# Graph attention with residual norm on eight cores: weights, node sum, evacuations and compares moved between engines

## The chip, the cores and the metric

The kernel runs on all 8 cores of one Trainium2 chip; each core computes 512 of the 4096 rows of the output, without talking to the others. The time is that of the device, in microseconds, of the slowest core; three runs of the kernel before gave 113.52, 113.74 and 113.76, median 113.74. Five engines work beside each other on a core: TensorE (PE; its weight loads are PEld), VectorE (DVE), ScalarE (ACT), GpSimd (POOL) and SyncE (SP), which here issues transfers only.

## What is computed

```python
ht = (h @ W).reshape(n_nodes, N_HEADS, N_HIDDEN).transpose(1, 0, 2)
src = jnp.einsum('hnd,hd->hn', ht, a[:, :N_HIDDEN, 0])
tgt = jnp.einsum('hnd,hd->hn', ht, a[:, N_HIDDEN:, 0])
e = src[:, :, None] + tgt[:, None, :]
e = jnp.where(e >= 0, e, SLOPE * e)
e = jnp.where(adj_mat[None, :, :] > 0, e, MASK_VAL)
attn = jax.nn.softmax(e, axis=-1)
h_prime = jnp.einsum('hnm,hmd->hnd', attn, ht)
...
x = _layernorm(x + _L0_gnn_ref(x, adj, L0_gnn_W, L0_gnn_a), axis=-1)
```

There are 4096 nodes, 128 features, 4 heads of 32, a slope of 0.01, and an adjacency matrix of int32 with about 16 ones in a row. A row with no edge gets the mean over all nodes; for this a tiny multiple of the sum over all nodes is added to every row.

## The kernel before, in words

The exponential of a leaky sum is a product of one factor of the source and one of the target, in two versions: one for sums above zero, one below. So for each head the kernel needs two masks over (target, own row): is there an edge, and is there an edge with a sum below zero. It multiplies the masks (fp8, as stationary operand) by weighted features, split into three bf16 parts each, so that the products are exact enough.

**Tiles.** The 4096 targets are 32 tiles of 128. Four tiles are a group; a head has 8 groups, the four heads 32 groups (g = 0 to 31). Own rows are 4 blocks (j) of 128.

**Opening.** SyncE loads W, own x, x in four pieces, then the adjacency in 8 chunks (the fifth and later wait for a conversion to free a buffer); ScalarE's queue loads a, broadcast. VectorE forms a's products with W (L424, L426), wsrc and wx. TensorE warms up with 36 matmuls, makes the own scores (L662) and then the projections of the 32 tiles (L680), three tiles to a bank of a ring of three banks. Even fills are copied to features by ScalarE (L359), odd ones by VectorE (L476). GpSimd folds x over the nodes meanwhile (L267, later L293). The largest target score is found through a transpose (L490, L494, L495, L693), and tdiff (L498) goes to ScalarE for the factors et.

**Compares.** For each head and tile, one instruction compares the own scores with the tile's target scores and gives below. ScalarE does 118 of the 128 (L351), VectorE ten (L468), of the first head only.

**Masks.** VectorE converts adjacency chunks to edges (L437), makes kmat from below and edges (L457), and in some groups also jmat, an exclusive or of kmat and edges (L550). kmat has four buffers, jmat two. Without jmat, TensorE multiplies edges by one half of the parts (99 columns) and kmat by both (198 columns), 16 matmuls each (L727); with jmat, kmat and jmat by one half each, 99 columns both. BY_XOR says which groups have jmat: 12.

**Splits.** VectorE weights features by the factors and splits them into three parts, in runs of 8 or 16 tiles; a run is three steps (L522, then L529 twice). BESIDES gives for each group, in order, what VectorE does beside its kmat: "s" a split step, "c" a conversion, "v" a compare.

**Combining.** When a head's sums are done, ScalarE copies them out (L386) and GpSimd joins them (L321 to L326), VectorE takes the reciprocal (L580), and GpSimd adds the head to y (L329, L334). VectorE does this for the last head itself, and the layer norm. The node sum reaches the sums as three bf16 parts through matmuls (L720), made by GpSimd (L306).

## Time and profile before

| | us |
|---|---|
| median of three runs | 113.74 |
| span of the profiled execution, slowest core (6) | 111.4 |
| spans of the eight cores | 109.0 to 111.4 |
| TensorE busy | 84.9 |
| VectorE busy | 91.9 |
| ScalarE busy | 78.3 |
| GpSimd busy | 52.8 |

The span goes from the first to the last instruction of the core; the rest of the device time lies around it. For the profiled execution only the span is given; the median of the runs lies 2.34 us above it. Busy times of an engine don't add up to the span, since an engine waits for others or is waited for at different times.

### The profile page before, as it was taken

How to read it: one execution, taken by the hardware profiler on the slowest of the kernel's cores; microseconds unless marked ns; L12 is line 12 of the kernel's file. 1: busy time of each engine (PE TensorE's matmuls, PEld its weight loads, DVE VectorE, ACT ScalarE, POOL GpSimd, SP SyncE). 2: the span in 40 equal slices, each digit the busy share in tenths (PEclk: the TensorE clock that was granted, in tenths of full speed). 3: DMA queues.
4: the chain of work that ended last, by engine and by line, in shares of the span. 5: the costliest groups of instructions: out<-in, count | busy, mean ns of one | idle time of the engine just before them, and what ended most of it. 6: DMA issues, size and time to landing. Idle time of an engine off the chain costs nothing.

```text
span 111.4 us, 2812 instructions; the slowest of 8 cores (109.0 to 111.4 us)
## 1 busy us (share of the span) xinstructions
PE 84.9 (76%) x1153; PEld 77.7 (70%) x1153; DVE 91.9 (83%) x151; ACT 78.3 (70%) x137; POOL 52.8 (47%) x54
## 2 busy tenths in 40 slices
PE   6704895592919599977899989999999874999400
PEld 6701594591409489867899989999999763899300
DVE  0005249999999999999999999999964999999880
ACT  4000058559859889999999999969999999900021
POOL 4000199500598869991288025029998419303000
PEclk9995569999999999999999999999999999999985
DMA  1999999986972779200000000000000000000003
GB/s 35 74 139 282 350 421 365 329 297 182 362 241 109 238 188 348 81 0 6 0 0 6 0 0 6 0 0 0 6 0 6 0 0 3 6 3 6 0 0 94
DMA packets 3245, 11.65 MB, mean 105 GB/s; under 512 B 288, under 2 KB 1568, under 8 KB 2208
## 3 DMA queue, kind: packets, MB, share of 16 engines
q1 hardware_dynamic: 2816, 11.21, 31.4%
q10 hardware_dynamic: 416, 0.26, 2.7%
q8 instruction: 9, 0.15, 0.5%
q14 instruction: 4, 0.03, 0.1%
HBM read 11.21 MB, written 0.26 MB: 103 GB/s over the span
## 4 chain that ended last, share of the span: by engine, by line
PE 30%; DVE 26%; issue 19%; POOL 10%; DMA 9%; ACT 2%; SPq 1%; DVEq 0%; POOLq 0%
PE acc L727 27%; DMA xT<-x_t 9%; POOL joined L321 8%; DVE kmat L457 5%; DVE own_parts L529 4%; DVE edges L437 3%; DVE jmat L550 3%; PE ring L680 3%; DVE own_below L468 3%; DVE features L476 2%; DVE own_parts L522 2%; DVE joined L605 1%; ACT y L403 1%; POOL own_parts L284 1%; ACT copied L386 1%
## 5 line engine op out<-in xcount | busy, mean ns | idle before, releaser
L351 ACT ACTIVATE xT<-ring,features 128x512 fp8e4<-128x512 f32 x64 | 37.5, 766 | 0.0
L727 PE MATMUL acc<-own_parts,kmat 128*128 128x198 bf16 (+1 forms) x384 | 33.2, 237 | 1.4 <-DVE kmat L457 1.4
L727 PEld LDWEIGHTS acc<-own_parts,kmat 128*128 128x128 fp8e4 x384 | 28.7, 96 | 2.2 <-DVE kmat L457 2.0
L351 ACT ACTIVATE own_below<-ring,features 128x512 fp8e4<-128x512 f32 x32 | 18.8, 850 | 0.0
L529 DVE TENSOR_TENSOR own_parts<-own_parts 128x528 f32<-128x528 f32 (+1 forms) x18 | 17.7, 981 | 0.2 <-POOL own_parts L284 0.2
L727 PE MATMUL acc<-own_parts,edges 128*128 128x99 bf16 x256 | 14.4, 207 | 3.3 <-DVE own_parts L529 2.7
L727 PEld LDWEIGHTS acc<-own_parts,edges 128*128 128x128 fp8e4 x256 | 13.0, 96 | 5.1 <-DVE own_parts L529 3.8
L321 POOL TENSOR_TENSOR joined<-copied 128x264 f32<-128x264 f32 x3 | 10.5, 3496 | 10.3 <-ACT copied L386 10.3
L351 ACT ACTIVATE own_below<-acc,features 128x512 fp8e4<-128x512 f32 x22 | 13.6, 688 | 0.4 <-DVE features L476 0.3
L359 ACT COPY features<-ring 128x396 f32<-128x396 f32 (+1 forms) x6 | 2.8, 470 | 15.3 <-PE ring L680 15.2
L457 DVE SCALAR_TENSOR_TENSOR kmat<-xT,edges 128x512 uint32<-128x512 uint32 (+2 forms) x18 | 13.0, 721 | 0.0
L680 PEld LDWEIGHTS ring<-wx,xT 128*128 128x128 f32 x64 | 9.1, 224 | 4.9 <-DVE features L476 2.9
L680 PE MATMUL ring<-wx,xT 128*128 128x132 f32 x64 | 9.6, 316 | 3.0 <-DVE features L476 2.5
L457 DVE SCALAR_TENSOR_TENSOR kmat<-own_below,edges 128x512 uint32<-128x512 uint32 x16 | 11.6, 722 | 0.0
L437 DVE TENSOR_SCALAR edges<-adj_rows 128x2048 fp8e4<-128x2048 int32 (+1 forms) x9 | 10.2, 1133 | 0.0
L550 DVE TENSOR_TENSOR jmat<-kmat,edges 128x512 uint32<-128x512 uint32 (+2 forms) x14 | 9.6, 688 | 0.3
L727 PE MATMUL acc<-adj_rows,kmat 128*128 128x99 bf16 (+1 forms) x128 | 9.7, 229 | 0.0
L727 PE MATMUL acc<-own_parts,jmat 128*128 128x99 bf16 x128 | 7.5, 208 | 2.1 <-DVE jmat L550 1.9
L727 PEld LDWEIGHTS acc<-adj_rows,kmat 128*128 128x128 fp8e4 x128 | 8.9, 96 | 0.1
L522 DVE TENSOR_TENSOR own_parts<-features,et 128x512 f32<-128x512 f32 (+1 forms) x9 | 8.7, 971 | 0.0
L306 POOL TENSOR_SCALAR mean_parts<-meanw 128x132 bf16<-128x132 f32 x6 | 8.5, 1413 | 0.5
L293 POOL TENSOR_TENSOR xfolded<-xfolded 128x512 f32<-128x512 f32 (+9 forms) x10 | 8.3, 826 | 0.7
(83 smaller groups left out, 103.6 us busy)
## 6 DMA issues: line engine op xcount, KB each, us to landing
adj_rows<-adj_t SPq DMA_DIRECT2D x8, 1024.0 KB, 9.3
xT<-x_t SPq DMA_DIRECT2D x4, 512.0 KB, 11.3
xoT<-x_own_t SPq DMA_DIRECT2D x1, 256.0 KB, 8.3
y<-x_own SPq DMA_DIRECT2D x1, 256.0 KB, 8.0
avec<-a ACTq DMA_DIRECT2D x1, 128.0 KB, 7.9
out<-y SPq DMA_DIRECT2D x1, 128.0 KB, 1.9
out<-y ACTq DMA_DIRECT2D x1, 128.0 KB, 1.9
wraw<-W SPq DMA_DIRECT2D x1, 64.0 KB, 4.1
```

Of the source, the lines that this page charges most:

```text
L293: ins = pool.tensor_tensor(xfolded[:, 0:left], xfolded[:, 0:left], xfolded[:, left:2 * left], ALU.add)
L306: ins = pool.tensor_scalar(both[:, :, z, part, :], meanw[:, :, :], 1.0 if z else -1.0, None, ALU.mult)
L321: link(pool.tensor_tensor(joined[:, :, :, :], part[:, :, :, 0, :], part[:, :, :, 1, :], ALU.add))
L351: nc.scalar.activation(below[g % CSLOTS][:, i * ROWS:(i + 1) * ROWS].bitcast(fp8), srow[h], ACT.Sign, bias=t[:, k % T, h:h + 1], saturate= ...
L437: ins = nc.vector.tensor_scalar(edges[:, k, cols].bitcast(fp8), adj_rows[:, k % ASLOTS, cols], 0.0, EDGE, ALU.is_gt, ALU.mult, saturate=False)
L457: nc.vector.scalar_tensor_tensor(kmat[:, g % KSLOTS, cols].bitcast(u32), below[g % CSLOTS][:, cols].bitcast(u32), BELOW_SHIFT, edges[:, g ...
L468: nc.vector.tensor_scalar(below[k // GT][:, k % GT * ROWS:(k % GT + 1) * ROWS].bitcast(fp8), s_negative[:, :], t[:, k, 0:1], 1.0, ALU.is_l ...
L522: ins = nc.vector.tensor_tensor(sides[:, :, :, 0, 0:D], h1[:, tiles, h, 0:D].unsqueeze(2).broadcast_to([P, end - first, 2, D]), et[:, tile ...
L529: ins = nc.vector.tensor_tensor(sides[:, :, :, part, :], sides[:, :, :, part - 1, :], upper[:, :, :, part - 1, :, 1], ALU.subtract)
L550: nc.vector.tensor_tensor(jmat[:, xor_before[g] % JSLOTS, cols].bitcast(u32), kmat[:, g % KSLOTS, cols].bitcast(u32), edges[:, g % G, cols ...
L680: last = nc.tensor.matmul(ring[:, p % RING, (z - first) * WIDE:(z - first + 1) * WIDE], xT[:, z * P:(z + 1) * P], wx[:, :], start=True, st ...
L727: return nc.tensor.matmul(sums(h, j)[:, of], masks[:, cols].bitcast(fp8), parts16[h % VSLOTS][:, b * GT + i, 1::2][:, of], start=b == 0 an ...
```

## The change

The host now packs W, W transposed and a into one array, which ScalarE's queue loads; a's products are one matmul with a masked a. x comes in five pieces, alternately on ScalarE's and SyncE's queue. ScalarE alone copies the projections out. The features get a column of ones, written once by GpSimd, so that the split steps cover the factors too. The node sum is made by TensorE from the projected features, 32 matmuls against a matrix of ones: 8 before the maximum's transpose, 4 behind it, 8 before the first group and 4 in each of groups 1 to 3. The mean is added to each joined head by one instruction. Two score rows are filled in groups 2 and 3. VectorE does the first 16 compares of head 0 and eight of head 3, for which it negates that head's scores ("n"); the first conversion stands behind tdiff and the second behind the first kmat. jmat is made right behind kmat, in 14 groups. The third head's reciprocal, product and sum into y are VectorE's, at the end. Own x and the result are laid out by partition.

```diff
-    XCOLS = N // XCH
+    X_CUTS = (0, 512, 1024, 2048, 3072, 4096)
...
-    BY_XOR = ((0,), (0,), (0, 0, 1, 1), (1,))
-    BESIDES = {0: "", 1: "scs", 2: "scs", 3: "scsv", 4: "scs", 5: "scsv", 6: "scs", 7: ""}
-    BESIDES.update({g: "s" for g in range(G, ALLG)})
...
-    READ_AT, INVERT_AT = (7, 6, 5), (6, 6, 6)
...
-    EARLY = {0: 1, 2: 1, 4: 2, 6: 2, 8: 1}
-    BY_VECTOR_EARLY, BY_VECTOR_LATE = (3, 4, 9, 10, 15, 16, 21, 22), (27, 31)
+    BY_XOR = ((0,), (0, 0, 0, 1), (0, 0, 1, 1), (1,))
+    BESIDES = {0: "css", 1: "sc", 2: "css", 3: "sc", 4: "css", 5: "sc", 6: "sss", 7: "ss", 10: "sn"}
+    BESIDES.update({g: "s" for g in range(8, ALLG) if g not in BESIDES})
+    BESIDES.update({16: "sv", 17: "sv", 18: "sv", 19: "sv", 20: "sv", 21: "sv", 22: "sv", 23: "sv"})
+    BY_VECTOR_EARLY = tuple(range(16))
+    VECTOR_GROUPS = tuple(range(24, 32))
+    BY_VECTOR_LATE = tuple(g * GT + GT - 1 for g in VECTOR_GROUPS)
...
+    BEFORE_TMAX, BEFORE_TCOL, BEFORE_TDIFF = 12, 14, 16
+    ES_AT, MEAN_READ_AT = 6, 13
+    READ_AT = (7, 6, 5)
+    INVERT_AT = (20, 27)
+    BEFORE_EXP = 3
+    EARLY = {7: 1, 9: 1}
+    MEAN_PIECES = (8, 12, 20)
...
+    eng.dma_start(xT[:, X_CUTS[i]:X_CUTS[i + 1]], x_t[:, X_CUTS[i]:X_CUTS[i + 1]]).then_inc(x_in[i], 16)
...
-    sp.dma_start(wraw[:, :], W).then_inc(w_in, 16)
     sp.dma_start(xoT[:, :], x_own_t).then_inc(xo_in, 16)
-    for i in range(XCH):
-        sp.dma_start(xT[:, i * XCOLS:(i + 1) * XCOLS],
-                     x_t[:, i * XCOLS:(i + 1) * XCOLS]).then_inc(x_in[i], 16)
+    for i in range(1, XCH, 2):
+        load_x(sp, i)
...
+    link(pool.memset(head_mask[:, :], 1.0))
...
+    link(pool.memset(features[:, :, :, S - 1], 1.0))
...
-    for i in range(1, XCH):
...
-        ins = pool.tensor_tensor(xfolded[:, :], before, xT[:, i * XCOLS:(i + 1) * XCOLS], ALU.add)
...
-        ins = pool.tensor_tensor(xfolded[:, 0:left], xfolded[:, 0:left], xfolded[:, left:2 * left], ALU.add)
...
-            ins = pool.tensor_scalar(both[:, :, z, part, :], meanw[:, :, :], 1.0 if z else -1.0, None, ALU.mult)
...
+        pool.wait_ge(joined_used, h + 1)
+        pool.tensor_tensor(heads[:, :, h, :], heads[:, :, h, :],
+                           meanw[:, h, :].unsqueeze(1).broadcast_to([P, NT, K]), ALU.add).then_inc(heads_ready, 1)
...
+    join(0)
+    for h in range(1, H - 1):
+        join(h)
+        add_head(h - 1)
...
+    act.dma_start(wts[:, :], weights).then_inc(w_in, 16)
+    for i in range(0, XCH, 2):
+        load_x(act, i)
...
-            act.wait_ge(proj_filled, p + 1)
-            first, end = fill_tiles(p)
-            act.copy(features[:, first:end, :].rearrange("p t c -> p (t c)"),
-                     ring[:, p % RING, 0:(end - first) * WIDE]).then_inc(proj_read_act, 1)
+        act.wait_ge(proj_filled, p + 1)
+        first, end = fill_tiles(p)
+        act.copy(features[:, first:end, :, 0:K].rearrange("p t h k -> p (t h) k"),
+                 ring[:, p % RING, 0:(end - first) * WIDE].rearrange("p (c k) -> p c k", k=K)).then_inc(
+            proj_read, 1)
...
-    dve.wait_ge(a_in, 16)
-    link(nc.vector.tensor_tensor(wprod[:, :, :, :], w3.unsqueeze(2).broadcast_to([P, H, 2, D]),
-                                 avec[:, :, :, :], ALU.mult))
-    link(nc.vector.tensor_reduce(wa[:, :, :].rearrange("p k h -> p h k"), wprod[:, :, :, :], AX.X, ALU.add))
...
+    nc.vector.tensor_tensor(amask[:, :, :], a_cols.unsqueeze(2).broadcast_to([P, 2, H]),
+                            head_mask[:, :].unsqueeze(1).broadcast_to([P, 2, H]),
+                            ALU.mult).then_inc(amask_ready, 1)
+    nc.vector.tensor_copy(wx[:, :, 1:K], w_by_head)
+    dve.wait_ge(wa_filled, 1)
+    nc.vector.tensor_copy(wsrc[:, 0, :], wa_place[:, 0, 0:1].broadcast_to([P, P])).then_inc(wsrc_ready, 1)
+    nc.vector.tensor_copy(wx[:, :, 0], wa_place[:, 1, :]).then_inc(wx_ready, 1)
...
+    def negate(h):
+        dve.wait_ge(srow_filled, h + 1)
+        if h:
+            dve.wait_ge(below_by_vector, len(BY_VECTOR_EARLY))
+        nc.vector.tensor_scalar(s_negative[:, :], srow[h], -1.0, None, ALU.mult).then_inc(scores_copied, 1)
...
-        if p % 2:
-            dve.wait_ge(proj_filled, p + 1)
-            first, end = fill_tiles(p)
-            nc.vector.tensor_copy(features[:, first:end, :].rearrange("p t c -> p (t c)"),
-                                  ring[:, p % RING, 0:(end - first) * WIDE]).then_inc(proj_read_dve, 1)
-            for k in range(first, end):
...
-    convert(0)
...
+    negate(0)
+    for k in BY_VECTOR_EARLY[:BEFORE_TMAX]:
+        compare(k)
+    dve.wait_ge(proj_read, FILLS)
     nc.vector.tensor_reduce(tmax[:, :], t.rearrange("p t h -> p h t"), AX.X, ALU.max).then_inc(tmax_ready, 1)
-    make_k(0)
...
+    for k in BY_VECTOR_EARLY[BEFORE_TMAX:BEFORE_TCOL]:
+        compare(k)
     dve.wait_ge(tmax_filled, 1)
-    link(nc.vector.tensor_reduce(tcol[:, :], tmax_place, AX.X, ALU.max))
-    nc.vector.tensor_scalar(tdiag[:, :], ident[0:H, 0:H], tcol[:, :], None, ALU.mult).then_inc(tdiag_ready, 1)
-    convert(1, 0)
+    nc.vector.tensor_reduce(tcol[:, :], tmax_place, AX.X, ALU.max).then_inc(tcol_ready, 1)
+    for k in BY_VECTOR_EARLY[BEFORE_TCOL:BEFORE_TDIFF]:
+        compare(k)
     dve.wait_ge(tall_filled, 1)
     nc.vector.tensor_copy(tall[:, :], tall_place).then_inc(tall_copied, 1)
-    convert(1, 1)
+    for k in BY_VECTOR_EARLY[BEFORE_TDIFF:]:
+        compare(k)
+    convert(0)
     dve.wait_ge(et_ready, 1)
...
+            ins = nc.vector.tensor_tensor(sides[:, :, :, 0, :],
...
     split_step()
+    make_k(0)
+    convert(1)
...
             make_k(g)
+        if by_xor(g):
+            make_j(g)
...
+                negate(H - 1)
...
-        if by_xor(g):
-            make_j(g)
-        if h and b == INVERT_AT[h - 1]:
-            dve.wait_ge(joined_used, h)
-            nc.vector.reciprocal(rden[:, :, h - 1:h], heads[:, :, h - 1, D:K]).then_inc(rden_ready, 1)
+        if g in INVERT_AT:
+            h = INVERT_AT.index(g)
+            dve.wait_ge(heads_ready, h + 1)
+            nc.vector.reciprocal(rden[:, :, h], heads[:, :, h, D]).then_inc(rden_ready, 1)
     dve.wait_ge(group_summed, max(ALLG - KSLOTS, xor_groups[-1 - JSLOTS] + 1))
         make_j_piece(ALLG - 1, first, end)
-    dve.wait_ge(heads_added, H - 1)
+    near = heads[:, :, H - 2, 0:D]
+    y_near = y[:, :, F - 2 * D:F - D]
+    dve.wait_ge(heads_ready, H - 1)
+    link(nc.vector.reciprocal(rden[:, :, H - 2], heads[:, :, H - 2, D]))
+    link(nc.vector.tensor_tensor(near, near, rden[:, :, H - 2].unsqueeze(2).broadcast_to([P, NT, D]), ALU.mult))
+    link(nc.vector.tensor_tensor(y_near, y_near, near, ALU.add))
+    dve.wait_ge(heads_added, H - 2)
     for j in range(NT):
...
+    dve.wait_ge(mean_read, 1)
+    for i in banks:
+        after(i)
+        step(i, nc.vector.tensor_tensor(last_head[:, rows[i], :], last_head[:, rows[i], :],
+                                        meanw[:, H - 1, :].unsqueeze(1).broadcast_to([P, JB, K]), ALU.add))
...
+    def sum_nodes(count):
+        for _ in range(count):
+            z = summed_tiles.pop(0)
+            pe.wait_ge(proj_read, z // PER + 1)
+            last = nc.tensor.matmul(mean_place.rearrange("p (h k) -> p h k", h=H), onesf[:, :],
+                                    features[:, z, :, 1:S], start=z == 0, stop=z == T - 1)
...
+    pe.wait_ge(amask_ready, 1)
+    nc.tensor.matmul(wa_place.rearrange("p e h -> p (e h)"), w_t, amask[:, :, :].rearrange("p e h -> p (e h)"),
+                     start=True, stop=True).then_inc(wa_filled, 1)
...
+    sum_nodes(MEAN_PIECES[0])
     pe.wait_ge(tmax_ready, 1)
     nc.tensor.transpose(tmax_place, tmax[:, :], ident[:, :]).then_inc(tmax_filled, 1)
-    pe.wait_ge(tdiag_ready, 1)
-    nc.tensor.matmul(tall_place, onesf[:, :], tdiag[:, :], start=True, stop=True).then_inc(tall_filled, 1)
-    for h in range(1, H):
-        fill_was_read(pe, FILLS - RING + (h - 1 - FILLS) % RING)
-        fill_srow(h)
+    sum_nodes(MEAN_PIECES[1] - MEAN_PIECES[0])
+    pe.wait_ge(tcol_ready, 1)
+    nc.tensor.matmul(tall_place, tcol[:, :].broadcast_to([H, P]), ident[0:H, 0:H],
+                     start=True, stop=True).then_inc(tall_filled, 1)
+    fill_srow(1)
+    sum_nodes(MEAN_PIECES[2] - MEAN_PIECES[1])
     for g in range(ALLG):
                 pe.wait_ge(scores_copied, 1)
+                pe.wait_ge(mean_read, 1)
             if h >= 2:
                 pe.wait_ge(sums_copied, h - 1)
-        if g == MEAN_AT:
-            pe.wait_ge(xsum_ready, 1)
-            nc.tensor.matmul(mean_place, xfolded[:, 0:1], wx[:, :], start=True, stop=True).then_inc(mean_filled, 1)
-        for j in range(NT if b == MEAN_FROM else 0):
-            if h == 0 and j == 0:
-                pe.wait_ge(mean_split, 1)
-            if j % JB == 0:
-                first = h % 2 * NT + j
-                nc.tensor.matmul(places[:, first:first + JB, 0:2 * KP], ones[:, :],
-                                 mean_parts[:, h, :].unsqueeze(1).broadcast_to([P, JB, 2 * KP]),
-                                 start=False, stop=False, skip_group_check=True)
+        if g in (2, 3):
+            fill_srow(g)
+        if 0 < g and summed_tiles:
+            sum_nodes(min(4, len(summed_tiles)))
```

On TensorE, ahead of the first group, the order before is (acc, ring and small are places in PSUM):

```order
L680 MATMUL ring<-wx,xT 128x132 x32
L687 MATMUL small<-wsrc,xoT 128x4 x4
L691 MATMUL small<-ident,tmax 4x128
L693 MATMUL small<-tdiag,onesf 128x4
L662 MATMUL ring<-xoT,wsrc 128x512 x3
L727 MATMUL acc<-own_parts,edges 128x99 x16
```

And in the changed kernel:

```order
L639 MATMUL ring<-wx,xT 128x132 x32
L646 MATMUL small<-wsrc,xoT 128x4 x4
L617 MATMUL acc<-features,onesf 128x132 x8
L652 MATMUL small<-ident,tmax 4x128
L617 MATMUL acc<-features,onesf 128x132 x4
L655 MATMUL small<-ident,tcol 128x4
L609 MATMUL ring<-xoT,wsrc 128x512
L617 MATMUL acc<-features,onesf 128x132 x8
L679 MATMUL acc<-own_parts,edges 128x99 x16
```

Twelve sums over nodes stand ahead of the small product from which tdiff comes, and two score rows have moved behind.

On VectorE, in groups 18 and 19 (head 2), before:

```order
L457 SCALAR_TENSOR_TENSOR kmat<-own_below,edges 128x512
L529 TENSOR_TENSOR adj_rows<-adj_rows 128x32x33
L550 TENSOR_TENSOR jmat<-kmat,edges 128x512
L457 SCALAR_TENSOR_TENSOR kmat<-own_below,edges 128x512
L529 TENSOR_TENSOR adj_rows<-adj_rows 128x32x33
L550 TENSOR_TENSOR jmat<-kmat,edges 128x512
```

In the changed kernel:

```order
L401 SCALAR_TENSOR_TENSOR kmat<-own_below,edges 128x512
L482 TENSOR_TENSOR jmat<-kmat,edges 128x512
L459 TENSOR_TENSOR own_parts<-features,et 128x32x33
L420 TENSOR_SCALAR xT<-s_negative,features 128x512
L401 SCALAR_TENSOR_TENSOR kmat<-own_below,edges 128x512
L482 TENSOR_TENSOR jmat<-kmat,edges 128x512
L464 TENSOR_TENSOR own_parts<-own_parts 128x32x33
L420 TENSOR_SCALAR xT<-s_negative,features 128x512
```

jmat stands right behind its kmat, and each group has a compare for head 3 more.

On VectorE, between the last jmat and the last reduction, before:

```order
L550 TENSOR_TENSOR jmat<-kmat,edges 128x128
L592 BN_STATS stats<-y 128x6 x4
L605 TENSOR_REDUCE joined<-acc 128x132 x2
```

In the changed kernel:

```order
L482 TENSOR_TENSOR jmat<-kmat,edges 128x128
L529 RECIPROCAL rden<-heads 128x4
L530 TENSOR_TENSOR heads<-heads,rden 128x4x32
L531 TENSOR_TENSOR y<-y,heads 128x4x32
L534 BN_STATS stats<-y 128x6 x4
L546 TENSOR_REDUCE joined<-acc 128x132 x2
```

Three instructions for the third head have come between jmat and the statistics.

## Rows read from the trace of the kernel before

**Rows 1.** Busy time, share of the span and instructions, from the page.

```profile
PE 84.9 (76%) x1153; PEld 77.7 (70%) x1153; DVE 91.9 (83%) x151; ACT 78.3 (70%) x137; POOL 52.8 (47%) x54
```

**Rows 2.** Timeline of VectorE, opening: start, duration, line, operation, tiles [idle before].

```profile
15.96 2.98 DVE L468 TENSOR_SCALAR own_below<-s_negative,features 128x512 fp8e4<-128x512 f32 x2
...
28.10 0.36 DVE L498 TENSOR_TENSOR tdiff<-features,small 128x128 f32<-128x128 f32 x1
...
29.06 0.68 DVE L522 TENSOR_TENSOR own_parts<-features,et 128x512 f32<-128x512 f32 x1
...
30.00 1.80 DVE L529 TENSOR_TENSOR own_parts<-own_parts 128x528 f32<-128x528 f32 x1 [0.18 <-POOL own_parts L284]
```

**Rows 3.** Timeline of TensorE, projections and own scores.

```profile
12.34 5.89 PE L680 MATMUL ring<-wx,xT 128*128 128x132 f32 x36 [0.44 <-DMA xT<-x_t]
...
22.37 2.12 PE L680 MATMUL ring<-wx,xT 128*128 128x132 f32 x16 [1.27 <-DVE features L476]
24.32 0.95 PE L687 MATMUL small<-wsrc,xoT 128*128 128x4 f32 x8
```

**Rows 4.** TensorE's waits: total us, times, longest.

```profile
PE ring L680 <- DVE features L476: 2.5, 2, 1.3
PE acc L727 <- DVE jmat L550: 2.3, 3, 1.2
```

**Rows 5.** Timeline of VectorE, main part: compare, kmat; conversion, split; split, jmat.

```profile
42.49 0.51 DVE L468 TENSOR_SCALAR own_below<-s_negative,features 128x512 fp8e4<-128x512 f32 x1
42.92 0.68 DVE L457 SCALAR_TENSOR_TENSOR kmat<-own_below,edges 128x512 uint32<-128x512 uint32 x1
...
51.24 1.22 DVE L437 TENSOR_SCALAR edges<-adj_rows 128x2048 fp8e4<-128x2048 int32 x1
52.37 0.70 DVE L529 TENSOR_TENSOR own_parts<-own_parts 128x528 f32<-128x528 f32 x1
...
72.45 1.25 DVE L529 TENSOR_TENSOR adj_rows<-adj_rows 128x1056 f32<-128x1056 f32 x1
73.62 0.68 DVE L550 TENSOR_TENSOR jmat<-kmat,edges 128x512 uint32<-128x512 uint32 x1
```

**Rows 6.** Chain that ended last: start, us, what.

```profile
53.77 10.32 PE acc L727 x144
...
95.52 6.92 PE acc L727 x144
```

**Rows 7.** Timeline of VectorE beside GpSimd's joins.

```profile
57.80 1.19 DVE L457 SCALAR_TENSOR_TENSOR kmat<-xT,edges 128x512 uint32<-128x512 uint32 x1
...
85.14 0.18 DVE L580 RECIPROCAL rden<-heads 128x4 f32<-128x4 f32 x1 [2.59 <-POOL heads L326]
```

**Rows 8.** Timeline of GpSimd, joins of heads 0 and 1.

```profile
56.60 0.71 POOL L321 TENSOR_TENSOR joined<-copied 128x264 f32<-128x264 f32 x1 [0.29 <-ACT copied L386]
...
59.55 1.33 POOL L326 TENSOR_TENSOR heads<-joined 128x132 f32<-128x132 f32 x1
...
74.58 8.49 POOL L321 TENSOR_TENSOR joined<-copied 128x264 f32<-128x264 f32 x1 [6.11 <-ACT copied L386]
```

**Rows 9.** Timeline of VectorE, tail.

```profile
103.19 0.73 DVE L592 BATCH_NORM_STATS2 stats<-y 128x6 f32<-128x96 f32 x4
104.24 1.05 DVE L605 TENSOR_REDUCE joined<-acc 128x132 f32<-128x396 f32 x2 [0.32 <-PE acc L727]
```

**Rows 10.** Stretches: us, busy (instructions) of each engine, TensorE clock, DMA share, GB/s.

```profile
5.00:10.00 5.00, 0.19 (x2) 0.18 (x2) 1.37 (x6) 0.00 (x0) 0.00 (x0) 0.88 0.99 192
...
12.30:15.30 3.00, 2.96 (x13) 2.99 (x14) 0.33 (x1) 1.17 (x2) 1.71 (x1) 0.50 1.03 389
```

**Rows 11.** Timeline of VectorE, kmat and jmat side by side.

```profile
96.98 0.69 DVE L457 SCALAR_TENSOR_TENSOR kmat<-xT,edges 128x512 uint32<-128x512 uint32 x1
97.70 0.69 DVE L550 TENSOR_TENSOR jmat<-kmat,edges 128x512 uint32<-128x512 uint32 x1
```

222 lines of the change are left out of this document (90 added, 132 removed).

## The prediction

> **What bounds the kernel now.** Read first the engines' busy times, then the lists of waits, then the timelines of TensorE, VectorE and GpSimd one after the other. No engine is full over the whole span: VectorE is busy 91.9 us of 111.4, TensorE 84.9 [rows 1]. So the question is stage by stage. Everything below is the slowest core, number 6.
>
> The opening lasts until VectorE starts the first split of weighted features at 29.06 us [rows 2]. The projections start at 12.34, just released by a transfer of x [rows 3], and while they run TensorE waits 2.5 us in two places for VectorE's evacuations [rows 4]. VectorE is late because two compares that it does between evacuations take 2.98 us together, while GpSimd is folding x [rows 2]; the same compare takes 0.51 us at 42.49, and frees its place after 0.43 [rows 5].
>
> In the main part TensorE runs without a wait from 53.77: 144 matmuls in 10.32 us, the later 144 (exclusive-or groups) in 6.92 [rows 6]. Sixteen matmuls on the wide kmat take about 1.45 and sixteen narrow ones 0.73 to 0.75, so an ordinary group costs 2.2 us and an exclusive-or group 1.5. Then it waits 2.3 us for jmat [rows 4]. That wait starts with VectorE, which stood still 2.59 us until GpSimd had joined head 1 [rows 7], whose first addition took 8.49 us where the same one took 0.71 at head 0 [rows 8]. From there VectorE has hardly a lead left. Between 29 and 103 it has next to no other idle time, so it is the second bound, close behind TensorE. At the end VectorE has 0.32 us to spare before TensorE's last product (104.24) [rows 9].
>
> **Weights, x and projections.** The broadcast load of a and the product and reduction on VectorE go; one matmul, one mask and small copies come. The path starts with one load on ScalarE's queue, and x needs only 512 columns for its first tiles. But the 16 DMA engines are 0.99 busy in the window 5 to 10 [rows 10], at 192 GB/s; a second queue brings earlier issue, not bytes. I count what must land before the first projection: before it was W, a, own x and 512 KB; now 0.13 MB of weights, own x and, side by side, two pieces of 0.25 MB, about as much less as one small transfer. I take the start at 11.0, between 9.5 (the weights alone decide) and 12.3 (nothing gained).
>
> The Trainium skill ("DMA: Bandwidth & Descriptors", Issuing engines are not separate DMA queues) says that starting DMAs from several engines only saves issue time, since all run on the same 16 engines. By that alone the first product would stay near 12.3 and the sum below would be 1.3 us higher.
>
> A projection matmul takes 2.96/13 = 0.23 at a granted clock of 0.50 [rows 10] and 2.12/16 = 0.13 at the full clock [rows 3]. Of 64, 16 at the low one (TensorE again idles between warm-up and own scores) and 48 at the high one are 3.8 + 6.4 = 10.2, so 21.3. Evacuation is now ScalarE's alone, eleven copies between TensorE's fills of three tiles (six matmuls, 0.8 us); a VectorE copy is half a microsecond, and I take ScalarE's for no slower, so no wait of TensorE. The 2.5 us are gone, and VectorE's twelve early compares run without GpSimd beside them.
>
> What is late next is the node sum. TensorE now does, in order, the own scores (0.95 [rows 3]), 8 sums of the shape of a projection (two matmuls each, 8 x 0.265 = 2.1), the transpose, 4 more (1.06), and the small product: 21.3 + 0.95 + 2.1 + 0.25 (transpose) + 1.06 + 0.4 (small product, as two such matmuls) = 26.1 for tdiff, against 28.10 [rows 2]. VectorE's maximum and its compares fit beside this; the other 8 sums before the groups fit before the split is done. The factors are ready 0.96 later, 27.05, but VectorE has put the first whole conversion there (1.13 [rows 5]); it starts at 26.5 and ends at 27.6. So the split starts at **27.6 instead of 29.06**; bounds 26.1 and 28.9.
>
> **VectorE from the split to its last jmat.** Before, this is 29.06 to 103.19, 74.1 us [rows 2, 9]. Each instruction is counted by the distance to the next one's start [rows 5]: kmat 0.60, jmat 0.60, small split 0.62, large split 1.17, conversion 1.13, compare 0.43. A dependent instruction right behind its source starts after 0.72 instead of 0.60 (96.98 to 97.70 [rows 11]): 0.12 for each such pair.
> - In: conversion 1 and the first kmat, formerly done ahead of the split: 1.13 + 0.60 = 1.7.
> - Two more exclusive-or groups: 2 x 0.60 = 1.2. In all xor groups jmat now stands right behind kmat, formerly in 6 of 12: 8 x 0.12 = 1.0. Six adjacent pairs of split steps: 0.7.
> - Late compares: eight for two, 6 x 0.43 = 2.6. The second negation of scores, 512 elements like kmat: 0.6.
> - Sum: +7.8.
>
> GpSimd beside VectorE. At 57.80 kmat took 1.19 for its usual 0.68 [rows 7] while GpSimd joined head 0. That is 0.51 for one addition. For a shorter one I take less: 0.4 on average for each of a join's, 0.25 for each of the two that add a head; the ends are 0 and 0.6 (their own time, near the 0.71 of [rows 8]). So now 3 x 5 x 0.4 + 4 x 0.25 = 6.9 (nineteen instructions). Gone: the folds (the split at 30.00 took 1.80 for 0.70 [rows 2]; with its small neighbours I take 1.8), the parts of the mean (I take 0.5, between 0 and 1), the wait for factors (0.2), a last addition (0.1). In: one more addition in each of three joins, 3 x 0.4 = 1.2; the second join, which now competes like the others, 1.6, for the wait of 2.6. Together -2.4. The bounds: if an instruction of GpSimd costs VectorE nothing, the nineteen give back 6.9; if each costs its own 0.6, they add 4.5.
>
> So 7.8 - 2.4 = 5.4; the last jmat is out at 27.6 + 74.1 + 5.4 = **107.1**.
>
> The Trainium skill ("SBUF — State Buffer", Who interferes with whom) says that a VectorE instruction with two SBUF inputs contends with a GpSimd instruction that reads SBUF, and the loser is blocked for the whole of the other. This is the page against the change: it leaves all nineteen on VectorE's path. By it the sum would be 4.5 higher; the trace has half a microsecond (1.19 for 0.68), and the 8.49 for the other side.
>
> **TensorE beside it.** It starts at 27.6 + 2.4 = 30.0. Up to head 1 it has 8 x 2.2 and, new there, 12 node sums (3.2) and two score rows (1.7): 52.5, formerly 55.2. The four mean products (two matmuls each) leave. Head 1 then takes 6 x 2.2 + 2 x 1.5 = 16.2, which VectorE can feed: 8 x 0.60 + 2 x 0.72 + 0.62 + 7 x 1.17 + 0.60 = 15.7, plus 2.0 of GpSimd. In head 2 VectorE has 8 x 0.60 + 4 x 0.72 + 8 x 1.17 + 8 x 0.43 = 20.5 against 4 x 2.2 + 4 x 1.5 = 14.8. There TensorE must wait, 1.4 us in each xor group. That the matmuls of two groups shrink by 0.7 each is worth nothing there. ScalarE loses 14 compares, and VectorE has no wait for it now.
>
> **Tail.** Head 2's reciprocal, product and sum are now VectorE's, linked, between the last jmat and the statistics: 0.18 (the reciprocal [rows 7]) + 2 x 0.27 = 0.7, then 0.73 of statistics [rows 9]. The last reduction starts at 107.1 + 0.7 + 0.7 = 108.5 for 104.24. The added mean costs two small sums, 0.3. The loads of own x and the stores of the result now move 1 KB and more in a piece; the last store is at most a few tenths shorter, which I leave out. The adjacency loads are issued as before, when a conversion frees a buffer, and have 7 us or more to land. Span 111.4 + 4.3 + 0.3 = **116.0**. Median 113.74 lies 2.34 above the profiled span; with it, 118.3 us.
>
> **The order of chances.**
> 1. Forecast, VectorE is the bound through head 2: 118.3, own range 115.9 to 120.3. Chance 0.55.
> 2. GpSimd's instructions cost VectorE next to nothing. Its additions fall into gaps of 0.12 behind each kmat-jmat pair, which head 2 and 3 now have. For it: the 8.49 us, during which VectorE ran at its usual 0.68 and 1.25. Against it: 1.19 at 57.80. Time 118.3 - 6.9 = 111.4, **faster**; it decides from 4.6 us of the 6.9 on. With a start at 26.1 too it is 109.9. Chance 0.22.
> 3. No change, half of case 2 with an early start: 113.7. Chance 0.05.
> 4. GpSimd blocks fully (1.9 per head more): 118.3 + 4.5 = 122.8. For it: the fold at 30.00 cost 1.1. Against it: kmat lost 0.51, less than an addition. Chance 0.10.
> 5. GpSimd is shut out as at 74.58 and head 2 is joined late; VectorE stands at the tail for a join (4.3 us at head 0, 56.60 to 60.88 [rows 8], half of it hidden): 120.5. Chance 0.08.
>
> That VectorE never becomes the bound, so that TensorE alone decides (52.5 + 16.2 + 14.8 + 12 = 95.5 for the last product, about 105 us), the sum of VectorE's own instructions excludes: without any GpSimd its last jmat is still at 107.1 - 6.9 = 100.2.
>
> Below 0.2% nothing can be told from no change. Faster 0.22, same 0.05, slower 0.73. The range takes the forecast, case 5 and the centre of case 2: 111.2 to 120.8.
>
> **What would show it.** Right: first split near 27.6; kmat of head 1 without late TensorE; in groups 18 to 23 TensorE waits 4 us or more for kmat and jmat; VectorE without idle time from 28 to 107; statistics right behind the last jmat, and the last reduction not waiting for TensorE. Wrong: TensorE waiting less than 2 us in head 2, or kmat at 0.68 beside GpSimd's additions (case 2), a start before 26, or projections held by x.

## The result, and the profile after

The changed kernel takes 117.01 us, median of 4 runs (116.59 to 118.01), beside 113.75 us (113.52 to 114.31, 4 runs) for the kernel before on the same chip. The ratio is 1.0302, 95% interval 1.0216 to 1.0388: slower by 3.3 us. Ratios, here and below, compare only runs in the faster of the two states that the chip shows, so they can differ a little from the quotient of two medians. The forecast was 118.3, in a range of 111.2 to 120.8.

The profiled execution's slowest core is core 5, with a span of 114.8 us (the eight cores: 110.5 to 114.8; before 109.0 to 111.4). Its busy times answer to those of [rows 1]:

```profile
PE 91.4 (80%) x1209; PEld 85.2 (74%) x1209; DVE 92.7 (81%) x164; ACT 72.3 (63%) x128; POOL 20.7 (18%) x32
```

GpSimd went from 52.8 us to 20.7, ScalarE from 78.3 to 72.3. VectorE's busy time hardly grew, from 91.9 to 92.7, though it got more steps in the main part: it gave up work in the opening for them. Thus the sum over the span tells nothing of the loss. TensorE's list of waits does. Here is its part of the changed kernel's list (engine and line, what it waited for, us in total, times, longest):

```profile
PE acc L679 <- DVE kmat L401: 8.2, 9, 1.5
PE ring L639 <- DMA xT<-x_t: 4.1, 2, 3.8
```

Before, TensorE waited 2.5 us for evacuations and 2.3 for jmat [rows 4], and for kmat only 1.4 (from the list of the kernel before):

```profile
PE acc L727 <- DVE kmat L457: 1.4, 4, 0.6
```

The 2.5 us for evacuations are gone. In their place stand 4.1 us for x and 8.2 us for kmat.

**The opening.** TensorE's timeline of the changed kernel (start, us, engine and line, out<-in, shape, count, in brackets the idle time before and what ended it), answering to [rows 3]:

```profile
8.20 2.93 PE L639 MATMUL ring<-wx,xT 128*128 128x132 f32 x16 [0.32 <-DMA xT<-x_t]
14.90 8.27 PE L639 MATMUL ring<-wx,xT 128*128 128x132 f32 x48 [3.77 <-DMA xT<-x_t]
23.01 0.95 PE L646 MATMUL small<-wsrc,xoT 128*128 128x4 f32 x8
```

The first projection starts at 8.20 instead of 12.34. After 16 matmuls (the first eight tiles, 1,024 columns of x) TensorE stands for 3.77 us until the third piece lands. The stretches of the changed kernel show what was moved meanwhile (window, length, busy time and count of TensorE, of its weight loads, VectorE, ScalarE and GpSimd, then the granted clock, the DMA share and GB/s):

```profile
8.20:10.80 2.60, 2.60 (x15) 2.60 (x16) 0.79 (x2) 0.57 (x2) 0.00 (x0) 1.00 0.97 298
10.80:14.90 4.10, 0.33 (x3) 0.14 (x3) 2.09 (x6) 0.41 (x1) 0.00 (x0) 0.82 1.03 403
14.90:19.00 4.10, 4.10 (x18) 4.10 (x19) 2.56 (x6) 1.47 (x3) 0.00 (x0) 0.50 1.00 357
```

The DMA engines are full while TensorE waits; that part of what they carry is not x is shown further down, by a1_x_one_queue and d1_adj_held. And TensorE comes back at a granted clock of 0.50, 1.2 GHz: its 18 matmuls between 14.90 and 19.00 take 0.23 each, as those of [rows 10] did. The DMA issues in the changed kernel's page (transfer, queue, count, size, median us from issue to landing) show which transfers are late:

```profile
adj_rows<-adj_t SPq DMA_DIRECT2D x8, 1024.0 KB, 12.0
xT<-x_t ACTq DMA_DIRECT2D x2, 512.0 KB, 14.8
xT<-x_t SPq DMA_DIRECT2D x1, 512.0 KB, 10.3
```

**The main part.** VectorE's timeline of the changed kernel at its marks: the point from which the weights may be made, the first split (29.06 in [rows 2]), and one exclusive-or group of head 2 with its late compare:

```profile
27.22 0.39 DVE L436 TENSOR_TENSOR tdiff<-features,small 128x128 f32<-128x128 f32 x1
28.73 0.70 DVE L459 TENSOR_TENSOR own_parts<-features,et 128x528 f32<-128x528 f32 x1
...
79.01 0.48 DVE L420 TENSOR_SCALAR xT<-s_negative,features 128x512 fp8e4<-128x512 f32 x1
79.40 0.68 DVE L401 SCALAR_TENSOR_TENSOR kmat<-own_below,edges 128x512 uint32<-128x512 uint32 x1
80.12 0.69 DVE L482 TENSOR_TENSOR jmat<-kmat,edges 128x512 uint32<-128x512 uint32 x1
```

The compare stands ahead of kmat in VectorE's queue, and TensorE waits for kmat. Of TensorE's timeline, the groups of head 2 in the changed kernel:

```profile
77.25 0.90 PE L679 MATMUL acc<-adj_rows,kmat 128*128 128x99 bf16 x16 [1.47 <-DVE kmat L401]
80.14 0.91 PE L679 MATMUL acc<-adj_rows,kmat 128*128 128x99 bf16 x16 [1.26 <-DVE kmat L401]
87.85 0.91 PE L679 MATMUL acc<-adj_rows,kmat 128*128 128x99 bf16 x16 [0.96 <-DVE kmat L401]
90.74 0.91 PE L679 MATMUL acc<-adj_rows,kmat 128*128 128x99 bf16 x16 [1.25 <-DVE kmat L401]
93.72 0.89 PE L679 MATMUL acc<-own_parts,kmat 128*128 128x99 bf16 x16 [1.33 <-DVE kmat L401]
```

In the kernel before, none of head 2's four exclusive-or groups waits for kmat; the only wait in them is this one for jmat:

```profile
88.16 0.91 PE L727 MATMUL acc<-adj_rows,jmat 128*128 128x99 bf16 x16 [0.34 <-DVE jmat L550]
```

Here each of the four begins with a wait for kmat, 0.96 to 1.47 us long, and head 3 begins with one too.

**The tail**, VectorE's timeline of the changed kernel, answering to [rows 9]:

```profile
105.78 0.29 DVE L482 TENSOR_TENSOR jmat<-kmat,edges 128x128 uint32<-128x128 uint32 x1
105.99 0.17 DVE L529 RECIPROCAL rden<-heads 128x4 f32<-128x4 f32 x1
...
106.86 0.74 DVE L534 BATCH_NORM_STATS2 stats<-y 128x6 f32<-128x96 f32 x4
107.51 1.03 DVE L546 TENSOR_REDUCE joined<-acc 128x132 f32<-128x396 f32 x2
...
109.94 0.35 DVE L582 TENSOR_TENSOR y<-y,heads 128x64 f32<-128x64 f32 x2
```

A measure that I use for every kernel below is the stretch from the first split to the last head's addition into y (109.94 here): 81.2 us for the changed kernel, 77.3 (29.06 to 106.36) before. On the slowest core the loss is thus +3.9 in this stretch, −0.3 before it and nearly nothing behind it. On average over the eight cores the first split came at 26.6 instead of 27.7, and from split to addition it took 81.2 instead of 77.3, as on the slowest. So two questions remained: what makes the stretch longer, and why an opening that begins its projections 4 us sooner ends hardly sooner.

### The profile page after: what moved, and what is told of

It is laid out like the page before. It is cut to its first block, busy times and chain, and to the rows that moved or that the text cites. A ratio compares the mean times of both kernels' runs of the same rounds, so it can differ in the third digit from the quotient of the medians.

```text
span 114.8 us, 2902 instructions; the slowest of 8 cores (110.5 to 114.8 us)
## 1 busy us (share of the span) xinstructions
PE 91.4 (80%) x1209; PEld 85.2 (74%) x1209; DVE 92.7 (81%) x164; ACT 72.3 (63%) x128; POOL 20.7 (18%) x32
## 4 chain that ended last, share of the span: by engine, by line
PE 31%; ACT 24%; DVE 23%; DMA 11%; issue 6%; ACTq 1%; DVEq 0%
PE acc L679 18%; ACT own_below L301 16%; DMA xT<-x_t 11%; PE ring L639 7%; ACT xT L301 7%; DVE kmat L401 6%; DVE own_parts L464 4%; PE acc L617 4%; DVE edges L383 2%; DVE own_parts L459 2%; DVE jmat L482 2%; PE ring L609 2%; DVE xT L420 2%; DVE joined L546 1%; ACT y L353 1%
## 5 line engine op out<-in xcount | busy, mean ns | idle before, releaser
L679 PE MATMUL acc<-own_parts,kmat 128*128 128x198 bf16 (+1 forms) x384 | 31.4, 233 | 2.4 <-DVE kmat L401 2.4
L301 ACT ACTIVATE xT<-ring,features 128x512 fp8e4<-128x512 f32 x56 | 33.1, 881 | 0.0
L679 PEld LDWEIGHTS acc<-own_parts,kmat 128*128 128x128 fp8e4 x384 | 27.6, 96 | 2.9 <-issue 1.5
L265 POOL TENSOR_TENSOR joined<-copied 128x264 f32<-128x264 f32 x3 | 3.3, 1106 | 68.7 <-ACT copied L337 68.7
L639 PEld LDWEIGHTS ring<-wx,xT 128*128 128x128 f32 x64 | 10.8, 264 | 5.8 <-DMA xT<-x_t 4.0
L639 PE MATMUL ring<-wx,xT 128*128 128x132 f32 x64 | 11.2, 354 | 4.1 <-DMA xT<-x_t 4.1
L309 ACT COPY features<-ring 128x396 f32<-128x396 f32 (+1 forms) x11 | 5.2, 481 | 14.0 <-PE ring L639 14.0
L679 PE MATMUL acc<-own_parts,edges 128*128 128x99 bf16 x224 | 12.6, 207 | 1.5 <-DVE own_parts L464 1.5
L401 DVE SCALAR_TENSOR_TENSOR kmat<-own_below,edges 128x512 uint32<-128x512 uint32 x16 | 11.9, 747 | 0.0
L420 DVE TENSOR_SCALAR own_below<-s_negative,features 128x512 fp8e4<-128x512 f32 x16 | 6.8, 478 | 5.2 <-ACT features L309 5.2
L301 ACT ACTIVATE own_below<-acc,features 128x512 fp8e4<-128x512 f32 x16 | 9.8, 703 | 0.0
L383 DVE TENSOR_SCALAR edges<-adj_rows 128x2048 fp8e4<-128x2048 int32 x8 | 9.7, 1220 | 0.1
L679 PE MATMUL acc<-own_parts,jmat 128*128 128x99 bf16 x160 | 9.3, 207 | 0.2
L617 PEld LDWEIGHTS acc<-features,onesf 128*128 128x128 f32 x64 | 7.9, 190 | 1.5 <-issue 1.4
## 6 DMA issues: line engine op xcount, KB each, us to landing
xT<-x_t ACTq DMA_DIRECT2D x2, 512.0 KB, 14.8
xT<-x_t SPq DMA_DIRECT2D x1, 512.0 KB, 10.3
```

Source lines behind the costliest of these rows:

```text
L265: link(pool.tensor_tensor(joined[:, :, :, :], part[:, :, :, 0, :], part[:, :, :, 1, :], ALU.add))
L301: nc.scalar.activation(below[g % CSLOTS][:, i * ROWS:(i + 1) * ROWS].bitcast(fp8), srow[h], ACT.Sign, bias=t[:, k % T, h:h + 1], saturate= ...
L309: act.copy(features[:, first:end, :, 0:K].rearrange("p t h k -> p (t h) k"), ring[:, p % RING, 0:(end - first) * WIDE].rearrange("p (c k) ...
L383: ins = nc.vector.tensor_scalar(edges[:, k, cols].bitcast(fp8), adj_rows[:, k % ASLOTS, cols], 0.0, EDGE, ALU.is_gt, ALU.mult, saturate=False)
L401: nc.vector.scalar_tensor_tensor(kmat[:, g % KSLOTS, cols].bitcast(u32), below[g % CSLOTS][:, cols].bitcast(u32), BELOW_SHIFT, edges[:, g ...
L420: nc.vector.tensor_scalar(below[g % CSLOTS][:, k % GT * ROWS:(k % GT + 1) * ROWS].bitcast(fp8), s_negative[:, :], t[:, k % T, h:h + 1], 1. ...
```

## The experiments

All were timed beside the kernel before on their own chip, which took 112.71, 113.06 and 113.09 us in the three sets. The changed kernel was not run again in them, so where an experiment is compared with it, I compare ratios to the kernel before: 1 % is 1.1 us.

### x on one queue (a1_x_one_queue)

```diff
-            for i in range(1, XCH, 2):
+            for i in range(XCH):
                 load_x(sp, i)
...
-            for i in range(0, XCH, 2):
-                load_x(act, i)
```

> Changed kernel, but all five pieces of x on SyncE's queue in order, ahead of the adjacency; ScalarE's queue carries the weights alone. Theory (the third piece of x lands late because the adjacency of SyncE's queue runs beside ScalarE's): TensorE's wait of 3.8 us before tile 8 falls under 1, tdiff comes near 25 for 27.2 on the slowest core, 115 us. Rival (the bytes of x alone set it, whichever queue): the same waits, 117 us.

Measured: 111.43 us, ratio 0.9854 (0.9769 to 0.9940), 4.5% or some 5.1 us below the changed kernel's ratio, and below the kernel before. That is more than the theory expected, while TensorE's wait ahead of the 17th matmul fell from 3.77 us to 1.98 and not below 1. TensorE's timeline of this kernel:

```profile
6.66 1.96 PE L637 MATMUL ring<-wx,xT 128*128 128x132 f32 x16
10.60 7.34 PE L637 MATMUL ring<-wx,xT 128*128 128x132 f32 x48 [1.98 <-DMA xT<-x_t]
```

The same 16 matmuls start 1.5 us sooner and the 17th starts 4.3 us sooner. The 48 take 7.34 us instead of 8.27; the granted clock was 0.64 in the first 3.4 us of them, and 0.88 in the next 4. The first split is at 23.50 on its slowest core and at 21.1 to 22.1 on the others. Its page gives the transfers:

```profile
adj_rows<-adj_t SPq DMA_DIRECT2D x8, 1024.0 KB, 11.6
xT<-x_t SPq DMA_DIRECT2D x3, 512.0 KB, 9.2
xT<-x_t SPq DMA_DIRECT2D x2, 256.0 KB, 4.4
```

A 256 KB piece now lands 4.4 us after its issue (6.6 to 6.8 on two queues), a 512 KB piece after 9.2 (14.8 on ScalarE's queue). The stretch from split to addition stayed, at 80.95.

### No late compares on VectorE (a2_no_late)

```diff
-    BESIDES = {0: "css", 1: "sc", 2: "css", 3: "sc", 4: "css", 5: "sc", 6: "sss", 7: "ss", 10: "sn"}
+    BESIDES = {0: "css", 1: "sc", 2: "css", 3: "sc", 4: "css", 5: "sc", 6: "sss", 7: "ss"}
-    BESIDES.update({16: "sv", 17: "sv", 18: "sv", 19: "sv", 20: "sv", 21: "sv", 22: "sv", 23: "sv"})
-    VECTOR_GROUPS = tuple(range(24, 32))
+    VECTOR_GROUPS = ()
```

The second negation of the own scores goes too; ScalarE does all late compares.

> Changed kernel without the eight late compares on VectorE and without the second negation; ScalarE does these compares. Theory (VectorE's own instructions set the end of heads 2 and 3): 8 x 0.4 + 0.6 = 3.8 us less between the first split and the last jmat, of which TensorE lets through 3 or more: 113.2 to 114 us. Rival (the loss is in the opening, and VectorE's load in head 2 is only moved in time): 116 to 117 us. Second rival (ScalarE becomes late): kmat of the last groups waits for ScalarE.

Measured: 112.82 us, ratio 0.9954 (0.9903 to 1.0005), 3.5% below the changed kernel's. The stretch is 77.86, that is 3.4 less. The waits of TensorE in this kernel:

```profile
PE ring L635 <- DMA xT<-x_t: 4.4, 2, 4.0
PE acc L675 <- DVE kmat L397: 3.8, 5, 1.4
```

The kmat waits fell from 8.2 to 3.8 us, the wait for x stayed. The eight compares and the negation are worth 8 x 0.43 + 0.6 = 4.0 by the distances of [rows 5]; 3.4 came back, so nearly all of them lay on the path.

### No combining on GpSimd (a3_no_join)

```diff
             def join(h):
-                link(pool.tensor_tensor(joined[:, :, :, :], part[:, :, :, 0, :], part[:, :, :, 1, :], ALU.add))
...
+                pool.memset(heads[:, :, h, :], 1.0).then_inc(joined_used, 1)
...
+                pool.memset(heads[:, :, h, D:K], 1.0).then_inc(heads_ready, 1)
...
             def add_head(h):
-                link(pool.tensor_tensor(heads[:, :, h, 0:D], heads[:, :, h, 0:D],
...
+                pool.memset(heads[:, :, h, 0:D], 1.0).then_inc(heads_added, 1)
```

> Changed kernel in which GpSimd does not combine heads 0 to 2 but only fills their place with ones, by instructions that read nothing from SBUF; the joining and adding of these heads is left out. Theory (a GpSimd instruction that reads SBUF costs VectorE 0.25 us on average): VectorE's path shorter by 4 to 5 us, 112.5 to 113.5 us. Rival (GpSimd costs only where VectorE has gaps anyway): under 1 us, 116 to 117 us.

Measured: 111.28 us, ratio 0.9808 (0.9700 to 0.9915); the stretch is 75.94, 5.3 less than 81.2. This kernel leaves out the joining and adding of heads 0 to 2; the small fills in its place read nothing. So GpSimd's nineteen instructions together cost VectorE about 5.3 us, 0.28 each on average, somewhat more than the 4 to 5 expected. That they cost nothing (case 2) and that they block fully (case 4, 6.9 + 4.5 = 11.4 us) are both out.

### jmat behind the split (a4_jmat_behind)

```diff
-                if by_xor(g):
-                    make_j(g)
                 for what in BESIDES[g]:
...
+                if by_xor(g):
+                    make_j(g)
```

> Changed kernel with jmat behind the split step and compare of its group, as before. Theory (a jmat right behind its kmat starts 0.12 us late, six such groups up to group 23): 0.7 us of VectorE less, but jmat 1.6 us later for TensorE, which stands idle in head 2 anyway: 116.3 to 117.3 us. Rival (the order of jmat is a cause of its own, by letting GpSimd in at each gap): 2 us or more less.

Measured: 116.26 us, ratio 1.0300 (1.0185 to 1.0415), the changed kernel's own ratio. The stretch is 80.49, 0.7 less, but TensorE now waits for the other matrix:

```profile
PE acc L679 <- DVE jmat L482: 5.7, 4, 2.2
PE acc L679 <- DVE kmat L401: 1.3, 3, 0.8
```

The gaps of 0.12 us behind an adjacent pair are real and small. The order of kmat and jmat moves the wait, not the time: VectorE's load decides.

### The reciprocal one group later in the kernel before (b1_recip_later)

```diff
-    READ_AT, INVERT_AT = (7, 6, 5), (6, 6, 6)
+    READ_AT, INVERT_AT = (7, 6, 5), (6, 7, 6)
```

This is about GpSimd's addition of 8.49 us in [rows 8], on which two of the rivals rested.

> Kernel before with one number changed: VectorE takes head 1's reciprocal beside group 23 instead of 22. Theory (GpSimd gets in only when VectorE makes a gap, and VectorE makes one by waiting for it): the first addition of that join still lasts until VectorE's next gap or stop, and the 2.6 us wait moves and stays between 1.5 and 2.6; time within 0.5 us of before. Rival (GpSimd is only late by one group): the wait goes and the time falls by 1.5 to 2.3 us.

Measured: 113.03 us, ratio 0.9976 (0.9934 to 1.0017): no change that can be told. GpSimd's timeline of this kernel, then VectorE's:

```profile
75.62 10.83 POOL L321 TENSOR_TENSOR joined<-copied 128x264 f32<-128x264 f32 x1 [6.12 <-ACT copied L386]
```

```profile
85.25 0.68 DVE L550 TENSOR_TENSOR jmat<-kmat,edges 128x512 uint32<-128x512 uint32 x1
88.52 0.18 DVE L580 RECIPROCAL rden<-heads 128x4 f32<-128x4 f32 x1 [2.59 <-POOL heads L326]
```

The addition ends at 86.45, half a microsecond after VectorE had stopped (85.93) to wait for it. Given one group more, it took 2.3 us longer, and VectorE's wait of 2.59 is what it was [rows 7]. All eight cores show it alike, 8.49 us before and 10.8 here. So one group of time more did not end the addition; in both kernels it ended half a microsecond after VectorE paused.

### Node sums behind tdiff (b2_sums_behind)

```diff
-    MEAN_PIECES = (8, 12, 20)
+    MEAN_PIECES = (0, 0, 8)
```

> Changed kernel with none of the node sums ahead of the maximum and of tdiff, 8 behind the first score row and 4 in each of groups 1 to 6. Theory (12 sums of 0.265 us stand between the last projection and tdiff): tdiff 2 to 2.6 us earlier after the last projection, the first split 1.5 us or more earlier; in the groups TensorE has room, VectorE sets the end: 115 us where the changed kernel has 117. Rival (the sums are hidden behind VectorE's compares and maximum, or come back as a delay of head 0): under 0.5 us.

Measured: 115.34 us, ratio 1.0195 (1.0117 to 1.0273), 1.1% below the changed kernel's, though the two intervals overlap. On the profiled core tdiff starts at 25.86 and the split at 27.36, 1.4 us sooner than in the changed kernel, in spite of 5.4 us of waits for x; on average over the cores the split is at 25.3 for 26.6. The direction is as expected; its size, 1 to 1.7 us, is only roughly known.

### One queue and no late compares (c1_queue_no_late)

The edits of a1_x_one_queue and a2_no_late together.

> Changed kernel with x on one queue and without the late compares on VectorE. Theory (two independent causes, in the opening and in head 2): both gains add, 5 us and 3.5 to 4 us, so 107.5 to 108.5 us beside a changed kernel of 116.3. Rival (after an earlier start another bound takes part of it, ScalarE for the late compares): 109 to 110 us.

Measured: 108.47 us, ratio 0.9575 (0.9494 to 0.9656). From 1.0302 that is −7.3% where the two single edits had −4.5 and −3.5: they add up nearly in full. TensorE waits for kmat 4.3 us, and the stretch is 78.6.

### Four edits (c2_four_edits)

c1_queue_no_late, the node sums as in b2_sums_behind, and the number of exclusive-or groups back at 12:

```diff
-    BY_XOR = ((0,), (0, 0, 0, 1), (0, 0, 1, 1), (1,))
+    BY_XOR = ((0,), (0,), (0, 0, 1, 1), (1,))
```

> As the one before, with the node sums behind tdiff and with 12 exclusive-or groups instead of 14. Theory: the sums give 1.5 us, and the two groups in head 1 nothing or up to 0.7 (TensorE 0.7 more each, VectorE 0.7 less each, VectorE being late only in head 2): 106 to 107 us. Rival (head 0 and 1 are TensorE's): 107.5 to 108.5 us.

Measured: 105.19 us (105.02 to 105.62), ratio 0.9308 (0.9235 to 0.9380), lower than expected. This beats the kernel before by 7.9 us and the changed one by some 11 (by the ratios), with the change's main ideas (a's products on TensorE, node sums on TensorE, the smaller combining on GpSimd) kept. The first split is at 21.32, the stretch 77.3. TensorE's waits of this kernel:

```profile
PE acc L673 <- DVE kmat L395: 2.0, 3, 0.9
PE ring L633 <- DMA xT<-x_t: 1.7, 1, 1.7
```

It also showed the shut-out of GpSimd again, in a place where nothing waits for it. GpSimd's timeline of this kernel, then VectorE's:

```profile
50.91 9.88 POOL L264 TENSOR_TENSOR joined<-copied 128x264 f32<-128x264 f32 x1 [47.94 <-ACT copied L331]
```

```profile
59.01 1.25 DVE L453 TENSOR_TENSOR adj_rows<-features,et 128x1056 f32<-128x1056 f32 x1
60.40 0.94 DVE L395 SCALAR_TENSOR_TENSOR kmat<-own_below,edges 128x512 uint32<-128x512 uint32 x1
61.26 1.75 DVE L458 TENSOR_TENSOR adj_rows<-adj_rows 128x1056 f32<-128x1056 f32 x1
```

From 50.91 on VectorE's instructions followed each other at their usual distances (0.60 and 1.17) until one started 1.39 us after the one before, with 0.14 us between end and start. It ran for 0.94 instead of 0.68, and GpSimd's addition ended within it, at 60.79. After that the two alternated, each slowing the other. On the other cores the same addition took from 5.4 to 12.0 us.

### Adjacency held back (d1_adj_held)

In the changed kernel SP issues the adjacency's chunks right behind its own two pieces of x, while ScalarE's queue still has three. If that is why x is late, holding them must repair the opening without touching x's queues.

```diff
+            sp.wait_ge(x_in[XCH - 1], 16)
             for k in range(G):
```

> Changed kernel, x still on two queues, but SyncE issues the first adjacency chunk only when the last piece of x has landed. Theory (the adjacency on SyncE's queue takes the bytes from the pieces on ScalarE's queue): TensorE's wait for x inside the projections is as short as with one queue (under 2 us), the first split near 24, 112 to 113.5 us. Rival (two queues as such deliver x out of order or slowly): the wait stays at 3 us, 116 us. A cost of its own: adjacency later, a VectorE wait for it.

Measured: 114.10 us, ratio 1.0113 (1.0053 to 1.0173), above the 112 to 113.5 expected. The opening is repaired, on the slowest core by 5.3 us and on average over the cores by 4.2; TensorE's wait ahead of the 17th projection matmul fell from 3.77 us to 1.98, as with one queue. VectorE's timeline of this kernel:

```profile
21.90 0.39 DVE L437 TENSOR_TENSOR tdiff<-features,small 128x128 f32<-128x128 f32 x1
...
23.41 0.70 DVE L460 TENSOR_TENSOR own_parts<-features,et 128x528 f32<-128x528 f32 x1
```

and its page, for the transfers on ScalarE's queue (14.8 before the edit):

```profile
xT<-x_t ACTq DMA_DIRECT2D x2, 512.0 KB, 10.8
```

So it is the adjacency beside x that makes x late. But 2.7 of the 5.3 us were given back: the stretch became 83.87 long, as the adjacency was now late. Its page (here VectorE's conversions) and TensorE's waits say so:

```profile
L384 DVE TENSOR_SCALAR edges<-adj_rows 128x2048 fp8e4<-128x2048 int32 x8 | 9.8, 1222 | 2.5 <-DMA adj_rows<-adj_t 2.5
```

```profile
PE acc L680 <- DVE kmat L402: 10.4, 11, 1.8
```

One queue (a1_x_one_queue) gives the right order, x first, without a pause at x's end.

### Two queues in the kernel before (d2_before_two_queues)

```diff
-            for i in range(XCH):
+            for i in range(1, XCH, 2):
                 sp.dma_start(xT[:, i * XCOLS:(i + 1) * XCOLS],
...
+            for i in range(0, XCH, 2):
+                act.dma_start(xT[:, i * XCOLS:(i + 1) * XCOLS],
```

The two pieces stand behind the load of a on ScalarE's queue.

> Kernel before with its four pieces of x on two queues alternately (ScalarE first, behind a). Theory (the queue edit by itself costs): pieces 0 and 2 land later than on one queue, the first projection or the third piece is waited for by 2 us more: 114 to 116 us. Rival (only the changed kernel's earlier projections are sensitive; before, evacuations set the pace): within 0.7 us of before.

Measured: 113.95 us, ratio 1.0066 (1.0018 to 1.0114): slower by 0.7 us, where the changed kernel loses 5 by the same split, so between the two expectations. Inside the projections no core waits for x here. The pieces land about as before (10.6 us after issue on ScalarE's queue and 11.9 on SyncE's, 11.3 on one queue), and the profiled core waits 3.0 us for evacuations where it waited 2.5 [rows 4]. What this kernel loses shows at the start: its first projection is at 11.2 on average over the cores, and at 10.6 in the kernel before. Two things can protect it where the changed kernel has no protection: its projections start some 3 us later than those of the changed kernel (8.1 on average), when more of x is there, and slow evacuations hold them up. No run separates the two.

### No folding of x on GpSimd (d3_before_no_fold)

The kernel before, with the additions that fold x on GpSimd replaced by small fills:

```diff
-                ins = pool.tensor_tensor(xfolded[:, :], before, xT[:, i * XCOLS:(i + 1) * XCOLS], ALU.add)
...
+            pool.memset(xfolded[:, 0:1], 0.0).then_inc(x_folded, 1)
...
-                ins = pool.tensor_tensor(xfolded[:, 0:left], xfolded[:, 0:left], xfolded[:, left:2 * left], ALU.add)
...
+            pool.memset(xfolded[:, 0:1], 0.0).then_inc(xsum_ready, 1)
```

> Kernel before in which GpSimd does not fold x; the sum over nodes is left out (zero in its place). Theory (the folds slow VectorE's compares and so the evacuations of the projections, 2.5 us of TensorE's wait, and 1.8 us of the first splits): 3 to 4.5 us less, 108.5 to 110 us. Rival (the projections are bound by x or by TensorE's clock anyway): 1 to 2 us less, 111 to 112 us.

Measured: 107.30 us, ratio 0.9506 (0.9455 to 0.9556): 5.8 us less, more than expected. TensorE's and VectorE's timelines of this kernel:

```profile
10.21 7.99 PE L666 MATMUL ring<-wx,xT 128*128 128x132 f32 x64
```

```profile
23.39 0.69 DVE L423 TENSOR_SCALAR edges<-adj_rows 128x1024 fp8e4<-128x1024 int32 x1 [2.25 <-DMA adj_rows<-adj_t]
...
24.95 0.69 DVE L508 TENSOR_TENSOR own_parts<-features,et 128x512 f32<-128x512 f32 x1
```

All 64 projections run in one piece, and the first split is at 24.95 instead of 29.06; the stretch is 75.24 instead of 77.3. Of the 4.1 us in the opening, 2.1 are on this core an earlier start of the projections (10.21 for 12.34), which folding cannot have caused, as it began at 13.59 in the kernel before. But over all eight cores the projections start at 10.3 on average, beside 10.6 before, and the first split still comes 4.1 us sooner (23.6 for 27.7). So the price of GpSimd's folding, which the change removes, is about 4 us in the opening and 2.1 behind it. It is what the changed kernel had in hand and lost.

### Third head back on GpSimd (d4_third_head_back)

c2_four_edits with the third head's product and sum given back to GpSimd:

```diff
-    INVERT_AT = (20, 27)
+    INVERT_AT = (20, 27, 30)
...
+            add_head(H - 2)
```

> The kernel with four edits (105.2 us), with the third head's product and sum back on GpSimd and its reciprocal beside group 30. Theory (0.87 us of VectorE between the last jmat and the statistics are on the path; TensorE ends 0.2 us before the last reduction there): 0.3 to 0.7 us less, 104.5 to 104.9. Rival (GpSimd's two instructions cost VectorE the same in the last groups, or come too late): no change or slower by up to 0.5.

Measured: 105.20 us, ratio 0.9339 (0.9260 to 0.9418): no difference that can be told. From the first split to the last addition it takes 76.3 us on average over the eight cores, and 76.8 in c2_four_edits, so about half a microsecond less, as the theory had it; but it does not reach the time of the whole. The first split of the slowest core is at 22.53 here and at 21.32 there, and openings differ by as much from core to core. Whether the edit is worth anything stays open.

## Why the prediction came out as it did

The forecast, VectorE as the bound through head 2, is the case that occurred: 117.0 for 118.3. That the number came so near is in part luck: two errors of several microseconds in the opening nearly cancelled, and one in GpSimd's price went against what was left. Step by step, on the slowest core:

- **Start of the projections: wrong.** "I take the start at 11.0": measured 8.20, outside the bounds 9.5 to 12.3. I took the transfers as one full pipe and counted what must land; the weights (129 KB, one load) had landed at 4.6, and the first two pieces of x 6.6 and 6.8 us after issue. The second queue did not bring this: with x on one queue the profiled core starts at 6.66.
- **48 of 64 projections at the high clock, no wait: wrong.** "At the low one" I had the first 16; they ran at the high one, and of the 48 others 18 ran at 0.50, after a wait for x of 3.8 us that the sum did not hold at all. It stood only in the list of what would make the prediction wrong. The cause is shown by a1_x_one_queue and d1_adj_held: the adjacency on SP's queue takes bytes from x on ScalarE's. I had computed what was in front of the first projection and not what ran beside the third piece of x. Projections ended at 23.0 for the forecast's 21.3 (16 x 0.23 is 3.7 and not 3.8, which makes it 21.1).
- **The opening's end: off by 1.1.** 28.73 for 27.6. From the end of the projections to the split it took 5.7, for 6.3 forecast.
- **Two queues for x.** The Trainium skill ("DMA: Bandwidth & Descriptors", Issuing engines are not separate DMA queues) says that a second issuing engine saves only issue time. The DMA share of 0.97 to 1.03 in the three stretches above agrees: there was nothing to win. What the prediction drew from it for this kernel, a first product near 12.3, did not come (8.20). And the split cost 5 us, in the runs above.
- **VectorE's own steps, +7.8: right as far as taken apart.** The compares and the negation were priced at 2.6 + 0.6 for six compares more; taking out all eight and the negation, priced 4.0, gave 3.4. Of the eight jmats newly right behind their kmat, 0.12 each, a4_jmat_behind moved six away: 0.7 taken, 0.7 measured. The term for adjacent split steps, 0.7, was not tested by a run; in the changed kernel's timeline such steps start 0.73 to 0.74 apart where 0.62 is usual, as taken.
- **GpSimd beside VectorE, 6.9 for nineteen instructions: too dear.** The terms of 0.4 and 0.25 each add up to 7.0 by the prediction's own figures; measured were 5.3 in all (a3_no_join), 0.28 each, and slowed instructions in the changed kernel's timeline add up to about the same. With 1.6 less for the nineteen, the net is about −4 for the −2.4 of the sum.
- **Split to last jmat:** 77.3 us for the 79.5 of the forecast (28.73 to 105.99; before 74.1). Of the 2.2 us between them the step above gives 1.6. The other 0.6 lies in VectorE's own steps: without GpSimd the forecast has 72.6 (100.2 less 27.6), and a3_no_join has 72.0. Which step is too dear is not traced further.
- **Full blocking: it did not occur, as the forecast had it.** By the Trainium skill ("SBUF — State Buffer", Who interferes with whom) the loser waits for the whole of the other instruction. The measurement differs, and it decides: here both sides went on. VectorE's instructions were slowed to less than twice their time (the rows below), and GpSimd's first additions took 0.80 and 1.75. The other extreme, GpSimd shut out, stands in the kernel before (8.49 us), in b1_recip_later (10.83) and in c2_four_edits (9.88), among others, and meanwhile VectorE ran at its usual distances. In the changed kernel it occurred on none of the eight cores: no addition of its joins took over 2 us. VectorE's timeline of the changed kernel, at GpSimd's second join (71.91 to 76.64):

```profile
72.11 0.88 DVE L420 TENSOR_SCALAR xT<-s_negative,features 128x512 fp8e4<-128x512 f32 x1
72.92 1.19 DVE L401 SCALAR_TENSOR_TENSOR kmat<-own_below,edges 128x512 uint32<-128x512 uint32 x1
74.03 1.68 DVE L464 TENSOR_TENSOR adj_rows<-adj_rows 128x1056 f32<-128x1056 f32 x1
```

  The compare takes 0.88 for 0.48, kmat 1.19 for 0.68, the large split 1.68 for 1.25 [rows 5].
- **TensorE waits in head 2, 4 us or more: right**, 8.2 us for kmat over the whole kernel, 4.9 of them in the four exclusive-or groups of head 2: 0.96 to 1.47 each where the forecast had 1.4.
- **Tail: right.** From 105.99 to the reduction at 107.51 it took 1.52 for 1.4; the reduction did not wait for TensorE, whose last product had ended at 106.8.

The span came to 114.8 for 116.0, and the median lies 2.2 above it (2.34 taken).

What the prediction undervalued most is how much the change had in hand. It booked the end of the folding at 2.5 us of evacuation waits and 1.8 us of slowed splits; d3_before_no_fold shows 5.8 us. The changed kernel spent this gain in three places: x on two queues (5), the eight late compares with the negation (3.4 to 3.9), and the node sums ahead of tdiff with two more exclusive-or groups (3 together, by c2_four_edits against c1_queue_no_late, 0.9308 against 0.9575). Which of these last two has which share is only roughly settled; the sums alone had 1.1%. Together the three are 11 to 12 us, where 5.8 gained and 3.3 lost make 9.1; by this count the other parts of the change are worth 2 to 3 us, and no run takes them apart.

## What to carry to other kernels

Before an urgent transfer is split over two queues, list what each queue issues behind it: the queue that is through first starts the next tensor's bytes, and these slow the urgent rest. When work moves to an engine that is already close second, price it at its place in that engine's queue (a step ahead of kmat is a wait of TensorE, group after group), and look for the engine's share in the stage, not in the span. And when a stage is made to start sooner or to run without waits, ask again whether its input is there: x on two queues cost 0.7 us in the kernel before, and 5 in the changed one, whose projections start 2.5 us sooner and are not held up by evacuations.

## What the runs showed of the hardware

- A GpSimd addition whose operands lie in SBUF can stand for 5 to 12 us beside VectorE instructions with two inputs that follow each other without a gap: 8.49 (before), 10.83 (b1_recip_later), 9.88 (c2_four_edits, 5.4 to 12.0 on its other cores), where the same addition took 0.71 at head 0 of the kernel before. It ended when VectorE stopped, or when a VectorE instruction started 0.14 us after the end of its predecessor. Once both run, they alternate, and a GpSimd instruction costs VectorE 0.28 us on average (a3_no_join). What decides whether the first state sets in (the changed kernel's first additions took 1.75 and 0.80) stays open.
- A transfer issued later on another queue takes bytes from one issued earlier: the changed kernel issues its adjacency from 2.17 us on and the third piece of x before that, and yet a 512 KB piece of x on ScalarE's queue took 14.8 us beside it, 10.8 with the adjacency held back, 9.2 in one queue.
- TensorE came out of a 3.8 us wait at a granted clock of 0.50, and its next 18 matmuls took 0.23 us each where the 16 ahead of the wait had 2.93/16 = 0.18, and the 48 of a1_x_one_queue 7.34/48 = 0.15. There the wait of 2.0 us was followed by a clock of 0.64. But in d1_adj_held a wait of 1.98 us was followed by a clock of 1.00 and 48 matmuls in 5.67 us, 0.12 each, so the length of the wait alone does not settle it.
